# A two-layer graph attention kernel: drains as TensorE's signals, a fourth slot of gathered rows, attention's output in fours

### What does this kernel compute?

```python
# layer 0 (h = layer norm of x); e is a logit of an edge and head
e = jnp.sum(q[d_all] * k[s_all], axis=-1) / np.sqrt(HD)
p = jnp.exp(e - m[d_all]); alpha = p / z[d_all]
agg = jax.ops.segment_sum(alpha[:, :, None] * v[s_all], d_all, num_segments=n)
x = residual + agg.reshape(n, NH * HD) @ Wo + bo
return x + gelu(layer_norm(x) @ W1 + bf1) @ W2 + bf2
...
# layer 1
e = (edge_attr @ We).reshape(-1, H, C)
k_j = k[src] + e; v_j = v[src] + e
logits = jnp.sum(q[dst] * k_j, axis=-1) / np.sqrt(C)
...
conv = agg.reshape(n, D) + x @ Wskip + bskip
h = _ln(conv + x, g1, b1)
return _ln(ffn(h) + h, g2, b2)
```

### Which lines change?

Three things. `SLOTS`, the depth of `KV`, of its indices and of three small tiles, goes from 3 to 4. In the rounds each group on TensorE signals by a drain behind it instead of by its last matmul. Attention's output goes through PSUM in groups of four blocks: one signal, one residual addition of up to 512 columns, one bias product in layer 0.

```diff
-SLOTS = 3
+SLOTS = 4
...
-                    if n + 3 < G:
-                        indices(n + 3)
+                    if n + SLOTS < G:
+                        indices(n + SLOTS)
...
+        quads = [(b, min(4, NB - b)) for b in range(0, NB, 4)]
...
-                    last.then_inc(S["qe_ready"], 1)
+                    pe.drain().then_inc(S["qe_ready"], 1)
...
-                    last.then_inc(S["e_ready"], 1)
+                    pe.drain().then_inc(S["e_ready"], 1)
...
-                    te.transpose(logits_t, Ls[:, :], ident[:, :]).then_inc(S["lt_ready"], 1)
+                    te.transpose(logits_t, Ls[:, :], ident[:, :])
+                    pe.drain().then_inc(S["lt_ready"], 1)
...  (the same for at_ready and rce_ready)
-                    last.then_inc(S["agg_ready"], 1)
+                    pe.drain().then_inc(S["agg_ready"], 1)
...
-                for n in range(NB):
-                    k = n % 2
-                    pe.wait_ge(*done("res_ready", n + (NB * l - 1)))
+                for b, w in quads:
+                    bank = PS[b // 4 % 2]
+                    pe.wait_ge(*done("res_ready", b + (NB * l - 4)))
...
+                    for m in range(w):
+                        o, sums = bank[:, m * P:(m + 1) * P], AGG[:, (b + m) * P:(b + m + 1) * P]
+                        if l == 0:
+                            last = te.matmul(o, sums, Wo[:, :], start=False, stop=(m == w - 1))
+                        else:
+                            last = te.transpose(o, sums, ident[:, :])
+                    last.then_inc(S["att_ready"], w)
...
+                def residual(b, w):
+                    at = slice(b * P, (b + w) * P)
+                    dve.wait_ge(*done("att_ready", NB * l + b + w))
+                    v.tensor_tensor(Y[:, at], PS[b // 4 % 2][:, 0:w * P], (Y if l else X)[:, at], ALU.add).then_inc(S["res_ready"], w)
```

More of the change, by code:

```diff
@@ L453, in _ @@
                 if l == 0:
-                    def sum_residuals(n, k):
-                        pool.wait_ge(*done("res_ready", n + 1))
-                        at = ds(n * P, P)
+                    for b, w in quads:
+                        at = slice(b * P, (b + w) * P)
+                        pool.wait_ge(*done("res_ready", b + w))
                         pool.sem_inc(S["pool_go"], 1)
-                        g.tensor_tensor(X[:, at], X[:, at], Y[:, at], ALU.add).then_inc(S["x_summed"], 1)
-                    blocks(pool, sum_residuals)
+                        g.tensor_tensor(X[:, at], X[:, at], Y[:, at], ALU.add).then_inc(S["x_summed"], w)
                 else:
@@ L706, in turn_logits @@
                     pe.wait_ge(*done("rcs_ready", n + G * l))
-                    te.transpose(logits_t, Ls[:, :], ident[:, :]).then_inc(S["lt_ready"], 1)
+                    te.transpose(logits_t, Ls[:, :], ident[:, :])
+                    pe.drain().then_inc(S["lt_ready"], 1)
                 def turn_alpha(n):
                     pe.wait_ge(*done("alpha_done", n + (G * l + 1)))
-                    te.transpose(alpha_t, AL[:, :], ident[:, :]).then_inc(S["at_ready"], 1)
+                    te.transpose(alpha_t, AL[:, :], ident[:, :])
+                    pe.drain().then_inc(S["at_ready"], 1)
                 def spread_gains(n):
                     pe.wait_ge(*done("rcd_done", n + (G * l + 1)))
-                    te.matmul(gain_at_d, hsel[:, :], RCD[:, :], start=True, stop=True).then_inc(S["rce_ready"], 1)
+                    te.matmul(gain_at_d, hsel[:, :], RCD[:, :], start=True, stop=True)
+                    pe.drain().then_inc(S["rce_ready"], 1)
                 def add_up(n, q):
@@ L768, in _ @@
                 pe.wait_ge(*done("bias_made", 2))
-                for n in range(NB):
-                    k = n % 2
-                    pe.wait_ge(*done("res_ready", n + (NB * l - 1)))
+                for b, w in quads:
+                    bank = PS[b // 4 % 2]
+                    pe.wait_ge(*done("res_ready", b + (NB * l - 4)))
                     if l == 0:
[L774 to L777, removed]
+                        te.matmul(bank[:, 0:w * P].rearrange("p (b d) -> p b d", b=w), ones3[:, :], bo.unsqueeze(1).broadcast_to([3, w, D]),
+                                  start=True, stop=False)
+                    for m in range(w):
[5 more added lines that the diff above has]
+                    last.then_inc(S["att_ready"], w)
                 pe.wait_ge(*done("res_ready", NB * (l + 1)))
@@ L1126, in _, with residual_stats @@
                 written_out(round)
[L1128 to L1137, removed]
+                def residual(b, w):
+                    at = slice(b * P, (b + w) * P)
+                    dve.wait_ge(*done("att_ready", NB * l + b + w))
+                    v.tensor_tensor(Y[:, at], PS[b // 4 % 2][:, 0:w * P], (Y if l else X)[:, at], ALU.add).then_inc(S["res_ready"], w)
+                def residual_stats(b, w):
+                    dve.wait_ge(*done("res_ready", NB * l + b + w))
+                    for n in range(b, b + w):
+                        block_stats(Y, n)
+                residual(*quads[0])
+                for q, quad in enumerate(quads):
+                    if q + 1 < len(quads):
+                        residual(*quads[q + 1])
+                    residual_stats(*quad)
                 inv_std(2 if l == 0 else 4)
```

### What did one profiled run look like?

The page is one execution under the profiler, slowest core; times in us unless marked ns, Lnnn a source line. Parts: engine busy times, 40 slices in busy tenths (PEclk is TensorE's granted clock), DMA queues, the critical chain, the costliest instruction groups (busy, mean ns, idle before and its releaser), DMA issues. The chain is left out here.

```text
span 1810.4 us, 28827 instructions
## 1 busy us (share of the span) xinstructions
PE 1195.7 (66%) x6880; PEld 1023.5 (57%) x6880; DVE 1083.5 (60%) x2701; ACT 850.8 (47%) x2637; POOL 889.6 (49%) x1014
## 2 busy tenths in 40 slices
PE   2824666765666656679972576777776777776691
PEld 1324555665555545657632566766766766765491
DVE  5415666666665656654431667667666676677546
ACT  0502555655654555643440345555445456465452
POOL 1072665656665665411037155655556556554152
PEclk9967778778786887767996778887878877887696
DMA  6332445444454453410033354554445445452001
GB/s 140 92 115 85 126 153 155 156 152 141 139 157 148 155 160 108 129 71 1 13 101 108 103 161 150 164 165 152 153 157 164 155 149 165 158 169 90 17 1 36
DMA packets 100659, 222.37 MB, mean 123 GB/s; under 512 B 34875, under 2 KB 49754, under 8 KB 97069
## 3 DMA queue, kind: packets, MB, share of 16 engines
q0 software_dynamic: 39936, 109.11, 20.5%
q1 hardware_dynamic: 58071, 109.78, 18.7%
q10 hardware_dynamic: 2518, 1.92, 0.4%
HBM read 184.73 MB, written 36.00 MB: 122 GB/s over the span
## 5 line engine op out<-in xcount | busy, mean ns | idle before, releaser
L442 POOL DMA_INDIRECT KV<-kv_table,idx x832 | 808.7, 972 | 658.1 <-issue 545.5
L690 PE MATMUL PS<-QT,OHT 128*128 x1664 | 420.6, 341 | 277.9 <-issue 96.2
L690 PEld LDWEIGHTS PS<-QT,OHT 128*128 128x128 f32 x1664 | 330.3, 244 | 312.4 <-issue 311.2
L691 PE MATMUL PS<-QT,OHT 128*128 x1664 | 404.8, 331 | 24.5 <-issue 24.1
L691 PEld LDWEIGHTS PS<-QT,OHT 128*128 128x128 f32 x1664 | 331.7, 246 | 31.3 <-issue 31.2
L571 ACT ACTIVATE AGG<-AGG,PC,RCS x832 | 321.6, 387 | 3.2 <-issue 1.7
L726 PE MATMUL PS<-OH,KV 128*128 128x128 f32 x1664 | 251.8, 301 | 44.0 <-issue 28.8
L563 ACT ACTIVATE PC<-PS 128x4 f32<-128x4 f32 x208 | 35.8, 172 | 512.4 <-PE PS L726 257.7
L939 DVE TENSOR_TENSOR KV<-KV,PS 128x1024 f32<-128x1024 f32 x104 | 126.0, 1212 | 245.6 <-remote 180.9
L726 PEld LDWEIGHTS PS<-OH,KV 128*128 128x128 f32 x1664 | 229.8, 215 | 49.0 <-issue 45.5
L946 DVE TENSOR_TENSOR PR<-KV,PS 128x512 f32<-128x512 f32 x208 | 141.2, 679 | 160.1 <-remote 89.9
(11 more groups left out here) (152 smaller groups left out, 1372.3 us busy)
## 6 DMA issues: line engine op xcount, KB each, us to landing
REL<-rel_dram SPq DMA_DIRECT2D x52, 512.0 KB
window_dram<-OH SPq DMA_DIRECT2D x26, 1024.0 KB
OH<-window_dram SPq DMA_DIRECT2D x52, 512.0 KB
KV<-kv_table,idx POOLq DMA_INDIRECT x832
EA<-in_edge_batch SPq DMA_DIRECT2D x52, 256.0 KB
kv_table<-KV SPq DMA_DIRECT2D x52, 128.0 KB, 1.7
X<-in_x SPq DMA_DIRECT2D x2, 832.0 KB, 11.3
GATES<-edge_gates SPq DMA_DIRECT2D x8, 208.0 KB, 8.2
```

The lines of the kernel that those rows point to most:

```text
L442: g.indirect_dma_start(KV[:, s, j, :], None, kv_table, bass.IndirectOffsetOnAxis(ap=idx[:, s, j:j + 1], axis=0)).then_inc(gathered[s][hh], 16)
L690: te.matmul(o, OHT[:, q // 2, 0, e0:e0 + P], QT[:, ds(blk, P)], start=True, stop=False)
L691: last = te.matmul(o, OHT[:, q // 2, 1, e0:e0 + P], QT[:, ds(blk + P, P)], start=False, stop=True)
```

### How fast was the old version?

| | before |
|---|---|
| median of 3 runs | 1797.42 us (1793.93 to 1800.17) |
| profiled execution: its time, its span | 1812.19 us, 1810.4 us |
| TensorE matmul busy | 1195.7 us, 66% |
| VectorE busy | 1083.5 us, 60% |
| GpSimd busy | 889.6 us, 49% |
| ScalarE busy | 850.8 us, 47% |
| mean granted clock of TensorE | 0.793 |

### What did the forecast say?

It took the loop of gathered rows between GpSimd, VectorE and TensorE to bound the rounds; 73 us in layer 0, 96 us in layer 1 and 6 us for attention's output made 175 us, 1797 to 1622 us, range 1530 to 1725.

### What happened to the run time?

Change in run time: +18.5%.

The kernel became slower: 2136.8 us median (2117.0 to 2142.4, 10 runs) beside 1797.8 us before (1789.7 to 1814.1, 10 runs), a ratio of 1.185 with a 95% interval of 1.180 to 1.190.

What follows compares the result with a forecast made beforehand.

Steps and rivals of the forecast that it cites:

- The drains: TensorE in layer 1's rounds: 15 a round at an estimated 0.2 us each, 3 to 4 us; effect on signal arrival nothing.
- the fourth slot: GpSimd's gathers in the rounds: one round further ahead, layer 0 to 22.3 us (73 us saved), layer 1 to 25.2 (96 us).
- the 175 us: Whole kernel: predicted total saving, 73 us in layer 0, 96 us in layer 1 and 6 us from attention's output.
- a wrong reading of a wait: VectorE's addition to gathered keys: its 5.42 us wait was taken to end with a landing gather; such waits 88.5 us in 400.
- The other side: Rounds: drains over 0.5 us each, 7.5 us a round, layer 1 at 28.9 us, layer 0 no gain; 1815 us; slower 0.08.
- the slots' gain: Rounds: the saving expected with four slots, 2.8 us a round in layer 0 and 3.7 us in layer 1.
- A smaller slip: Layer 1's rounds: a round before the change was taken as 28.9 us, by counts of gathers.
- Attention's output in fours: Between the stages: saves waits between engines; no row sized it, 6 us allowed.

### Why was the prediction wrong?

**The main cause.** The drains cost the 340 us. With the drains alone on the kernel before it took 2118.6 us; with all else of the change but no drains 1807.6 us, both against 1803.4 us of before; and with bare drains that signal nothing, behind matmuls that signal as before, 2163.0 us against 1813.2 us. It is the stop that costs: TensorE begins nothing behind a drain until the drain lets go. That matters here because TensorE's signals come late beside GpSimd's batches of eight gathers. Before, TensorE ran its next groups while a signal was out: 94 of 200 signals of weighted sums came within 0.1 us behind another one, though such a group takes about 1 us, so its work was done before. With the drains it is 1 of 197. A drain behind the second or fourth query group of a round lets go 1.0 to 1.8 us after the last gather of a batch in 74 of 104 cases, and the weighted sums, by whose signal GpSimd begins its next batch, only then begin. Why the signals come late stays open. The wait between batches in layer 0 grew from about 2.5 us to 4.5 us or 7.7 us, and a round, which has two batches, from 25.1 to 30.8 us; in layer 1 from 26.5 to 34.0 us. This sums to 343 us over the rounds.

**The step that failed first** is the one that said the fourth slot lets GpSimd run one round further ahead, so that its own pace of 20.2 us a round bounds layer 0 next and TensorE layer 1; this was to give 169 of the 175 us. With four slots alone the kernel took 1833.0 us against 1803.4 us, 2% more. GpSimd did run one round further ahead at the start, and then waited just as long for a slot, about 2.5 us ahead of a batch in layer 0. A deeper buffer lets a producer run ahead of a consumer with hiccups; here the consumer's signal (the weighted sums) was itself late until the producer's batch had ended, so each batch still waited for the next signal, and only the distance between them was longer.

**Under it lay a wrong reading of a wait.** I took VectorE's wait ahead of its addition to the gathered keys for rows that land late, because it ended 1.5 us behind a gather. The trace of before contradicts this: that gather belongs to rows that VectorE first needs 13.6 us later, and the rows of this addition were the batch that had ended at 1190.68, 14 us ahead of its start at 1204.91. What ended the wait was the edge product's increment at 1204.82, and it is so in 55 of the 56 waits of over 0.3 us; past the first four rounds of layer 1 the last gather of the needed batch lay at least 9.6 us behind in each of them. I set the edge product aside because it "had long been done" by its record; that record ends at 1200.19, and its signal came 4.6 us later. More room for rows could not shorten a wait for TensorE's signal.

**What was right in it:** the gathers do set the pace of layer 0's rounds. With half of them left out the kernel took 1500.8 us, and a round of layer 0 17.6 us in place of 25.1 us; in layer 1 it was 24.5 in place of 26.5 us. The link is not the rows, which lay ready, but TensorE's signals, which come when a batch has ended.

**The drains were mis-sized.** I took 0.2 us each, for a weight load that no longer overlaps, 3 to 4 us a round in layer 1, and nothing in layer 0, where I thought TensorE had room by its 16.2 us of work in 25.1 us. Measured by the rounds it was 5.7 us in layer 0 and 7.5 us in layer 1. The restart was near the 0.2 us: in the trace of the changed kernel the first matmul begins 0.21 us (median) after a drain lets go, 140 us for 676 drains, an estimate. The rest, some 200 us by this estimate, falls to what I counted as nothing: the drains wait for late signals. Those behind query groups alone let go 396 us in sum after the ends of their groups' records. Room by busy time was not room: the signals set the pace of a round, and the drains put TensorE's next work behind them. Taking back only the query groups' drains, 31% of all, gave back 39% of the loss; the drains behind them then did part of the waiting.

**The other side was named too small.** I gave 1815 us for the case that the drains cost 7.5 us a round. That was the right size for layer 1, but I let the slots' gain pay for it, and the slots gained nothing.

**A smaller slip:** I took 28.9 us for a round of layer 1 from a window that still held the fill of the slots at the layer's start; inside the rounds it is 26.5 us, so the room for a gain was smaller than I wrote.

**Attention's output in fours** (with GpSimd's sum of layer 0's residual in the same groups) was sized at 6 us and gave more, as far as two traces show; no run had it alone. From the first start to the last its matmuls span 799.1 to 822.8 us before in layer 0 and 808.9 to 819.3 us with the change less its drains, 23.7 against 10.4 us, and 12.9 against 6.9 us in layer 1: 19 us in all. Set against the slots' 30 us this leaves 11 us; the kernel without drains was 4 us slower by the medians.

### What carries over to other kernels?

A drain on TensorE is not a cheaper signal: it takes away the work that TensorE does while earlier signals are late, and here 676 of them cost about 0.5 us each; put one only where TensorE has nothing else to issue. Before a buffer is deepened, look at when the signal that frees a slot is given: if it comes a fixed time after the producer's own batch, the loop is serial and depth changes nothing. Read when TensorE's signals come from their increments or from the engines that wait for them, not from the records of its matmuls; and where an engine waits for several signals, look which came last before you name the cause.

### What did the runs show of the hardware?

TensorE's signals behind query groups were tied to GpSimd's batches, up to 40 us behind the matmuls' records: at the start of layer 1 in the changed kernel a query group's drain took 43.0 us, to 1161.28, while GpSimd gathered without pause until 1156.6, and TensorE's timeline shows the gap between its last matmul and the next group:

```profile
1120.52 0.49 PE L691 MATMUL PS<-QT,OHT 128*128 x2
1161.34 2.07 PE L701 MATMUL PS<-We,EA 128*128 128x256 f32 x4 [40.33 <-issue]
```

What holds the signals back (the traffic of the gathers, GpSimd's issue of them, or something else that both share) was not separated by any run. The Trainium skill, "SBUF — State Buffer", section "Who interferes with whom", says that a DMA never contends with a compute engine. With half of the gathers left out the same matmuls ran in rounds of layer 0 that were 7.5 us shorter, so some link between the gathers and TensorE is there; that it is a contention in SBUF is not shown.

Where no signal was late, the restart itself was small and steady. In TensorE's timeline after, the first matmul behind a drain began 0.23 us after the recorded end of the group ahead of it:

```profile
1501.12 4.20 PE L701 MATMUL PS<-We,EA 128*128 128x256 f32 x8 [2.81 <-issue]
...
1505.54 0.45 PE L707 MATMUL PS<-ident,Ls 128*128 128x128 f32 x1 [0.23 <-issue]
```

Where block addresses are loaded into registers ahead of the next group it was 0.97 us:

```profile
1511.24 0.48 PE L690 MATMUL PS<-QT,OHT 128*128 x2 [0.97 <-issue]
```

The chain of work that ended last shows the register load (L189) in between, 0.59 us:

```profile
1510.39 0.59 PEldq L189
```

The mean granted clock of TensorE, over stretches at 1.2 and 2.4 GHz, was 0.70 of full speed in the window of layer 0 with the drains, 0.78 before and 0.87 with half of the gathers left out; in layer 1 it was 0.81, 0.80 and 0.78, so there the stops did not go with a lower clock. By the records a round's matmuls took 20.3 us in place of 16.2 us in layer 0 and 23.0 in place of 19.4 us in layer 1, those of the weighted sums over both layers 357 ns each in place of 301 ns. How much of the 340 us is the clock's was not isolated.
